# Two nodes side by side on a partition: turning the last eight adjacency matrices at stride two, with x and the output in eight pieces

**Profiler page.** The page is one execution under the profiler, slowest core; times in us unless marked ns, Lnnn a source line. Parts: engine busy times, 40 slices in busy tenths (PEclk is TensorE's granted clock), DMA queues, the critical chain, the costliest instruction groups (busy, mean ns, idle before and its releaser), DMA issues.

```text
span 253.6 us, 3546 instructions
## 1 busy us (share of the span) xinstructions
PE 241.3 (95%) x1329; PEld 111.1 (44%) x1329; DVE 156.0 (62%) x256; ACT 103.3 (41%) x178; POOL 107.4 (42%) x97
## 2 busy tenths in 40 slices
PE   7899999999999999999999999999999999999970
PEld 6765673454444243333444344444434333334430
DVE  0436786767858998956969996667402205066462
ACT  2443574331575461543312222324557435333130
POOL 1420489299730000408256357699500002253752
PEclk9999999999999999999999999999999999999996
DMA  6999799300107999900010111000000000000112
GB/s 231 398 365 352 234 179 215 58 3 1 41 0 163 209 207 215 162 0 0 0 44 1 41 41 44 0 0 3 0 0 1 3 0 0 0 3 0 41 44 83
DMA packets 22960, 21.46 MB, mean 85 GB/s; under 512 B 1056, under 2 KB 21600, under 8 KB 22176
## 3 DMA queue, kind: packets, MB, share of 16 engines
q1 hardware_dynamic: 22688, 20.98, 32.8%
q0 software_dynamic: 256, 0.26, 0.3%
HBM read 19.14 MB, written 2.10 MB: 84 GB/s over the span
## 4 chain that ended last, share of the span: by engine, by line
PE 89%; ACT 4%; issue 2%; DMA 2%; POOL 1%; DVE 1%; POOLq 1%
PE pt L457 65%; PE ring L464 5%; PE ring L415 4%; PE ring L478 4%; PE ring L520 3%; PE ring L516 3%; PE ring L473 2%; PE ring L427 2%; PE ring L488 2%; DMA a_rows<-in_adj_dram 2%; ACT at L566 1%; POOL rstd L855 1%; ACT pt_sb L596 1%; ACT pt_sb L574 1%; POOLq L104 1%
## 5 line engine op out<-in xcount | busy, mean ns | idle before, releaser
L855 POOL TENSOR_TENSOR rstd<-var_eps,minus_half 128x8 f32<-128x8 f32 x32 | 52.2, 1644 | 125.1 <-DVE var_eps L727 125.1
L457 PE MATMUL pt<-at,z 128*64 128x512 f32 x384 | 85.4, 595 | 0.0
L457 PE MATMUL pt<-at,xf 128*64 128x512 f32 x256 | 57.5, 594 | 0.0
L574 ACT ACTIVATE pt_sb<-pt 128x512 f32<-128x512 f32 x40 | 23.9, 596 | 76.6 <-PE pt L457 76.4
L457 PEld LDWEIGHTS pt<-at,z 128*64 128x64 f32 x384 | 26.5, 137 | 50.0 <-issue 50.0
L735 DVE TENSOR_TENSOR xf<-y,rstd 128x512 f32<-128x512 f32 x32 | 25.8, 806 | 26.2 <-POOL rstd L855 26.2
L600 ACT ACTIVATE square<-y 128x512 f32<-128x512 f32 x32 | 20.2, 631 | 39.2 <-DVE y L722 26.9
L678 DVE STREAM_TRANSPOSE at<-a_rows 128x512 f32<-128x512 f32 x32 | 34.0, 1109 | 0.0
L457 PEld LDWEIGHTS pt<-at,xf 128*64 128x64 f32 x256 | 18.0, 137 | 32.1 <-issue 31.8
L457 PE MATMUL pt<-at,centred 128*64 128x512 f32 x128 | 29.1, 595 | 2.0 <-ACT at L566 1.5
L745 DVE TENSOR_TENSOR z<-ring,inv_sum 128x512 f32<-128x512 f32 x16 | 10.8, 688 | 30.6 <-PE ring L464 30.5
(11 more groups left out here) (73 smaller groups left out, 215.2 us busy)
## 6 DMA issues: line engine op xcount, KB each, us to landing
a_rows<-in_adj_dram SPq DMA_DIRECT2D x32, 256.0 KB, 6.7
a_rows<-in_adj_dram SPq DMA_DIRECT2D x6, 1024.0 KB, 7.6
a_rows<-in_adj_dram SPq DMA_DIRECT2D x4, 512.0 KB, 5.6
centred<-in_x_dram SPq DMA_DIRECT2D x8, 256.0 KB, 7.1
out_dram<-xf SPq DMA_DIRECT2D x8, 256.0 KB, 2.1
w_sb<-in_L_gnn_weight_dram POOLq DMA_DIRECT2D x2, 64.0 KB, 6.3
b_sb<-in_L_gnn_bias_dram POOLq DMA_DIRECT2D x2, 32.0 KB, 6.5
w_rows<-in_L_gnn_W_dram POOLq DMA_DIRECT2D x2, 16.0 KB, 5.4
```

Source lines behind the costliest of these rows:

```text
L457: last = nc.tensor.matmul(pt[n % 2][g * feat:(g + 1) * feat, :], source[:, g * tiles + c, :], at[q % AT_SLOTS][:, g, c, :], start=(c == 0) ...
L574: nc.scalar.activation(pt_sb[n % 2][:, :], pt[n % 2][:, :], ACT.Copy).then_inc(pt_copied, 1)
L855: nc.gpsimd.tensor_tensor(cols_of(rstd, q), cols_of(var_eps, q), minus_half[:, :], ALU.pow)\
```

**Starting point.**

| what | value |
|---|---|
| time, median of 3 | 255.54 us (255.47 to 255.98) |
| the profiled execution | 255.54 us, its span in the trace 253.6 us |
| TensorE (PE) matmuls | busy 241.3 us, 95% of the span |
| VectorE (DVE) | busy 156.0 us, 62% |
| ScalarE (ACT) | busy 103.3 us, 41% |
| GpSimd (POOL) | busy 107.4 us, 42% |
| granted TensorE clock | 0.992 of full speed over the span |

**Task.**

```python
def layer(x, message):            # layer norm over the 64 features
    return _layernorm(x + message, axis=-1)

deg = clip(sum(A, axis=2, keepdims=True), 1.0, None)
x = layer(x, matmul(A / deg, x))                          # MEAN
x = layer(x, einsum('bnf,of->bno', matmul(A, x), W1))     # LINEAR
d = sum(A, axis=-1) ** -0.5
L = eye - d[:, :, None] * A * d[:, None, :]
polys = [eye, L]; polys += [2 L polys[-1] - polys[-2]] x 2
x = layer(x, sum_k (polys[k] @ x) @ W2[k] + b2)           # CHEB0, CHEB1, CHEB2
x = layer(x, A @ (x @ W3) + b3)                           # CONV
```

**Change tried.** For pairs 4 to 7, the node number becomes i*128 + u*64 + r*2 + v, with column 2*u + v: two neighbouring nodes lie in neighbouring columns of one partition. VectorE's turn of column c therefore reads every second float of two stretches of 64. The adjacency is loaded in the matching order of rows, still in four pieces of 256 KB with runs of 512 bytes. The x of such a pair is loaded, and its output stored, in eight pieces of 32 KB (four blocks of 32 partitions, two graphs), each with runs of 512 bytes where there were runs of 1 KB. Pairs 0 to 3 keep their layout, and the arithmetic on TensorE, ScalarE and GpSimd is unchanged.

```diff
-    a_blocks = adj.rearrange("b (i r t) (j m) -> b j r t i m", i=groups, r=group, m=P)
+    a_blocks = adj.rearrange("b (k r v) (j m) -> b j r v k m", r=group, v=2, m=P)
+    x_blocks = x.rearrange("(q g) (i u r v) f -> q i g r u (v f)", g=2, u=2, r=group, v=2)
+    out_blocks = out.rearrange("(q g) (i u r v) f -> q i g r u (v f)", g=2, u=2, r=group, v=2)
...
+        def part_of(i):
+            return slice(i * group, (i + 1) * group)
+
+        def blocks_of(t, i, g):
+            return t[part_of(i), g * tiles:(g + 1) * tiles, :].rearrange("r (u v) f -> r u (v f)", v=2)
...
                 for j in range(groups):
-                    own = to[j * group:(j + 1) * group, :, :].rearrange("r t (i m) -> r t i m", m=P)
+                    own = to[part_of(j), :, :].rearrange("r t m -> r (t m)")
+                    own = own.rearrange("r (v k m) -> r v k m", v=2, m=P)
                     sp.dma_start(own, a_blocks[b, j]).then_inc(a_loaded[b % A_BUFS], 16)
 
             def load_x(q):
                 if q >= SLOTS:
                     sp.wait_ge(bank_filled, fill_count(("x", q - SLOTS)))
+                    for i in range(groups):
+                        for g in range(2):
+                            sp.dma_start(blocks_of(centred[q % SLOTS], i, g), x_blocks[q, i, g])\
+                                .then_inc(x_loaded[q % SLOTS], 16)
+                    return
                 sp.dma_start(runs_of(centred[q % SLOTS]), x_view[q]).then_inc(x_loaded[q % SLOTS], 16)
 
             def store(q):
                 sp.wait_ge(norm_done, norm_count(CONV, q))
+                if q >= SLOTS:
+                    for i in range(groups):
+                        for g in range(2):
+                            sp.dma_start(out_blocks[q, i, g], blocks_of(xf[q % SLOTS], i, g))\
+                                .then_inc(stored[q % SLOTS], 16)
+                    return
                 sp.dma_start(out_view[q], runs_of(xf[q % SLOTS])).then_inc(stored[q % SLOTS], 16)
...
-                sp.wait_ge(stored[k], 16 * pairs // SLOTS)
+                sp.wait_ge(stored[k], 16 + 16 * 2 * groups)
...
-                dve.wait_ge(x_loaded[q % SLOTS], 16 * (q // SLOTS) + 16)
+                dve.wait_ge(x_loaded[q % SLOTS], 16 if q < SLOTS else 16 + 16 * 2 * groups)
...
-                blocks = a_rows[b % A_BUFS][:, :, :].rearrange("p t (i m) -> p (t i) m", m=P)
-                nc.vector.transpose(at[q % AT_SLOTS][:, g, c, :].rearrange("p (k r) -> p k r", r=group),
-                                    blocks[:, :, c:P:tiles]).then_inc(at_by_dve, 1)
+                blocks = a_rows[b % A_BUFS][:, :, :].rearrange("p t m -> p (t m)")
+                blocks = blocks.rearrange("p (k u m) -> p u k m", u=2, m=P)
+                first = c // 2 * 2 * group + c % 2
+                nc.vector.transpose(at[q % AT_SLOTS][:, g, c, :].rearrange("p (u k r) -> p u k r", u=2, r=group),
+                                    blocks[:, :, :, first:first + 2 * group - 1:2]).then_inc(at_by_dve, 1)
```

**After the run.** Change in run time: +1.6%.

The changed kernel took 259.58 us (median, 259.52 to 259.85) where the kernel before took 255.6 us. The ratio is 1.0155, with a 95% interval of 1.0138 to 1.0173. The profiled execution's span went from 253.6 to 257.7 us.

A forecast was written before the change was run, and what follows sets the result against it. The prediction took TensorE to bound the kernel until the last normalisation. Eight issues of 2.4 us plus 1.6 us to land, 4.0 us in place of 2.1 us, add 1.9 us: 257.5 us, 8 times in 10 between 256.2 and 258.8 us.

The forecast's parts named there:

- TensorE bounds the kernel up to its last matmuls, so shorter turns do not reach the end.: Until 241.2 us TensorE passes from product to product; none of the VectorE work saved in the turns reaches the end.
- A turn at stride two is shorter, by at most 0.42 us.: In VectorE's 32 turns of 1109 ns: reading every second float saves at most 13 us of VectorE's work.
- The cost lies in the last store.: Behind the last xf, written at 251.0 us: eight issues and the landing take 4.0 us in place of 2.1 us.
- the likeliest case: At the last store: 0.3 us an issue, eight take 2.4 us, landing 1.6 us later, +1.9 us in all.
- A piece of 64 runs is cheaper to issue than a transfer of 256 or 512 runs, 0.2 to 0.4 us, likeliest 0.3.: On SyncE, one store piece takes 0.2 to 0.4 us to issue, against 0.65 and 0.57 us for 256 KB loads.
- Only from 0.4 us for each issue on do the earlier pairs' stores run into the last one.: In SyncE's queue at the end: at 0.4 us an issue, the two pairs before delay the last store, about +3 us.
- The last piece lands 1.6 us behind its issue.: At the end of the last store: the data of its final piece are in place some 1.6 us after its issue.

**Why the prediction had the right cause and too small a size.**

The main cause of the slowdown is the eight issues of the last store, which SyncE does one after another behind the last normalisation, together with the queue that the pieces of the two pairs before leave. With the stores put back whole and everything else of the change kept, the kernel took 255.7 us, the time of before. With only the stores cut in eight pieces in the kernel of before, it took 259.89 us. The changed kernel takes 259.58 us.

- *TensorE bounds the kernel up to its last matmuls, so shorter turns do not reach the end.* Right. The turns fell from 1109 to 685 ns and VectorE was busy for 12.5 us less, yet the last xf is written at 250.92 us where it was 251.0 us. The kernel with the new turns and the old stores is not faster than before: its ratio is 0.9997 (0.9978 to 1.0016). Part of the time that VectorE won is seen as waiting: ahead of the operations that write the next power of the adjacency it stood idle for 37.5 us where it was 30.6 us, nearly all of it for TensorE.
- *A turn at stride two is shorter, by at most 0.42 us.* Right, and at that bound: 1109 - 685 = 424 ns. The Trainium skill says in "SBUF — State Buffer", section "Door 1: The DMA port swizzle (why `[64,N]` ≈ `[32,N]`)", that SBUF is accessed in lines of 16 bytes and that full bandwidth needs at least two hits in each line. The trace agrees with the two hits: a read every 16 bytes took 1109 ns, and one every 8 bytes 685 ns. The same note puts the stride that costs nothing at 4 float32, and there the measurement differs: 4 float32 is the stride that took 1109 ns.
- *The cost lies in the last store.* Right in place and in sign; the size was 4.0 us and not the 1.9 us of the likeliest case, and 1.4 us of it is a wait behind the stores of the two pairs before.
- *A piece of 64 runs is cheaper to issue than a transfer of 256 or 512 runs, 0.2 to 0.4 us, likeliest 0.3.* This is the step that failed. An issue of a piece took 0.463 us. I had scaled down 0.57 and 0.65 us, the issues of 256 KB loads, by the number of runs; but 32 runs of 1 KB took 0.469 us, 64 runs of 512 bytes 0.463 us, and 64 runs of 1 KB 0.44 us. Between 32 and 64 KB an issue did not get shorter with fewer runs or bytes. Eight of them cost 3.7 us and not 2.4 us. The trace of the kernel before already spoke against the scaling: a load of x of 256 KB with 256 runs that stood alone at 63.99 us was issued in 0.39 us, not 0.57 us, and the last store, with as many runs, in 0.37 us.
- *Only from 0.4 us for each issue on do the earlier pairs' stores run into the last one.* The mechanism was seen, but left out of the likeliest case with the small issue. Pair 5's xf is ready at 244.9 us, so sixteen pieces of pairs 5 and 6 keep SyncE until 252.3 us, and pair 7 waits 1.4 us. With the stores of pairs 4 to 6 whole and pair 7's in pieces, the kernel took 258.32 us, 1.26 us less than the changed kernel.
- *The last piece lands 1.6 us behind its issue.* This was 0.5 us too long and hid a part of the miss. The last piece landed 1.1 us behind the end of its issue; the page of the profile gives 1.6 us from the start of an issue to landing. With this term corrected as well, the sum is 250.92 + 1.4 + 3.7 + 1.1 = 257.1 us for the last landing, where it was 251.41 + 1.7 = 253.1 us: 4.0 us.

The Trainium skill says in "DMA: Bandwidth & Descriptors", section "Issuing engines are not separate DMA queues", that the time a sequencer needs to start a DMA is usually small relative to the DMA. The trace does not bear that out for pieces of 32 KB: one issue takes 0.463 us of the 1.6 us from its start to landing, and the last eight take over three times as long as the 1.1 us that are left at the end.

**What to carry to other kernels.**

Count the transfers that stand between the last result and the end, and price each at no less than what an issue takes in the trace where nothing holds it up (here 0.37 to 0.39 us for 256 KB); do not scale it down with bytes or runs. When three results come within some 6 us, add up their issues in order, because the last one also waits for those of the earlier ones. A layout that makes an engine off the path faster is worth nothing if its price is paid in the tail: here 13.3 us of turns bought nothing, and 7 more issues for each store cost 4.0 us.

**What was not expected of the hardware.**

A piece is no cheaper to issue than the whole. The last store of 256 KB on all 128 partitions, with 256 runs, was issued between 251.04 and 251.41 us, in 0.37 us; a piece of 32 KB on 32 partitions took 0.43 us by itself (the median of the last 24) and 0.463 us with the gap to the next. These are the rows of SyncE's queue in the kernel before, for a load of x that stood alone and for the last store:

```profile
63.99 0.39 SPq L364 DMA_DIRECT2D centred<-in_x_dram  x1
251.04 0.37 SPq L368 DMA_DIRECT2D out_dram<-xf  x1
```

The issues of the adjacency, 256 KB with 512 runs of 512 bytes on 32 partitions, stood at 2.61 / 4 = 0.65 us in the changed kernel as in the kernel before. The first eight pieces of x in the changed kernel, 32 KB with 64 runs of 512 bytes on 32 partitions, took 3.63 / 8 = 0.45 us each. Whether the runs or the bytes lengthen the issue of the adjacency, and from how many on, was not measured.

The x pieces did delay the adjacency a little. In SyncE's queue of the changed kernel, four loads of the adjacency stood behind sixteen pieces of x and started at 86.44 us; in the kernel before, they stood behind two whole transfers of x and started at 80.17 us.

```profile
77.84 8.55 SPq L376 DMA_DIRECT2D centred<-in_x_dram  x16
86.44 2.61 SPq L369 DMA_DIRECT2D a_rows<-in_adj_dram  x4
```

VectorE waited once, for 1.8 us, for such a load, as these rows of its timeline in the changed kernel show (start us, us, what, and the idle time before it).

```profile
90.72 1.29 DVE L702 STREAM_TRANSPOSE at<-a_rows 128x512 f32<-128x512 f32 x2
93.84 2.49 DVE L702 STREAM_TRANSPOSE at<-a_rows 128x512 f32<-128x512 f32 x4 [1.82 <-DMA a_rows<-in_adj_dram]
```

It cost nothing at the end, as VectorE waited for TensorE again at 99.44 us.
